# Moving the indirect DMA issues of GpSimd between the steps of a selective scan

**Profile.** One profiled execution on the slowest core, in us unless ns is written; L12 is line 12 of the kernel. 1 busy time (PEld: TensorE's weight loads), 2 busy tenths in 40 slices (PEclk: granted clock), 3 DMA queues, 4 the chain that ended last, 5 costly groups with the idle time before them and its releaser, 6 DMA issues. The chain is left out here.

```text
span 1158.1 us, 14155 instructions
## 1 busy us (share of the span) xinstructions
PE 1041.4 (90%) x4364; PEld 613.1 (53%) x4364; DVE 831.3 (72%) x997; ACT 686.1 (59%) x1408; POOL 745.0 (64%) x351
## 2 busy tenths in 40 slices
PE   8978899999889889888988986768999999999995
PEld 3333353444435435334443532423788898999895
DVE  7879999999999999999999999999341111111111
ACT  2767669758758767875864873554544444444441
POOL 5876676679769858868976976796334433333333
PEclk9989999999999999999999997888999999999998
DMA  2323632722633453372273345366279887888772
GB/s 56 88 96 90 176 89 93 199 91 90 181 104 112 124 148 116 94 200 83 97 182 102 124 119 153 103 175 173 58 180 205 195 211 186 192 197 209 191 175 23
DMA packets 103755, 158.60 MB, mean 137 GB/s; under 512 B 11922, under 2 KB 83042, under 8 KB 103680
## 3 DMA queue, kind: packets, MB, share of 16 engines
q1 hardware_dynamic: 85680, 127.62, 37.5%
q0 software_dynamic: 18000, 30.08, 14.0%
HBM read 126.06 MB, written 18.21 MB: 125 GB/s over the span
## 5 line engine op out<-in xcount | busy, mean ns | idle before, releaser
L684 POOL TENSOR_TENSOR hc<-hst,c_bc 128x1536 f32<-128x1536 f32 x126 | 433.2, 3438 | 158.7 <-DVE dbu L1692 155.9
L1273 PE MATMUL y_ps<-hc,ident 128*128 128x512 f32 x756 | 386.9, 653 | 87.3 <-POOL hc L684 87.1
L978 ACT ACTIVATE decay_ps<-delta,a_neg 128x512 f32<-128x512 f32 (+1 forms) x384 | 246.4, 679 | 217.1 <-DVE hst L1676 175.4
L1273 PEld LDWEIGHTS y_ps<-hc,ident 128*128 128x128 f32 x756 | 147.2, 205 | 290.0 <-issue 165.1
L1676 DVE TENSOR_TENSOR_SCAN hst<-decay_ps,dbu 128x1024 f32<-128x1024 f32 x115 | 263.4, 2290 | 19.6 <-issue 5.8
L1692 DVE TENSOR_TENSOR dbu<-du,b_bc 128x1536 f32<-128x1536 f32 (+1 forms) x128 | 252.2, 1970 | 1.6 <-DVE du L1545 1.2
L716 POOL DMA_INDIRECT out<-ys,token x72 | 111.9, 1554 | 193.2 <-DMA out<-ys,token 88.6
L1105 ACT ACTIVATE xp<-tr,affine 64x256 f32<-64x256 f32 (+3 forms) x160 | 77.5, 536 | 136.2 <-PE tr L1378 135.6
L1400 PE MATMUL hp<-xp,w_sb 64*128 64x256 f32 (+1 forms) x1440 | 152.6, 363 | 0.0
L1667 DVE TENSOR_TENSOR_SCAN hst<-decay_ps,dbu 128x512 f32<-128x512 f32 x118 | 141.3, 1198 | 0.2 <-DVE dbu L1692 0.2
L1400 PEld LDWEIGHTS hp<-xp,w_sb 64*128 64x128 f32 x1440 | 126.4, 188 | 19.9 <-issue 8.1
(11 more groups left out here) (240 smaller groups left out, 1062.8 us busy)
## 6 DMA issues: line engine op xcount, KB each, us to landing
b_bc<-b_scratch SPq DMA_DIRECT2D x64, 512.0 KB, 4.4
c_bc<-c_scratch SPq DMA_DIRECT2D x64, 512.0 KB, 5.4
w_sb<-w SPq DMA_DIRECT2D x40, 576.0 KB, 5.7
w_sb<-w SPq DMA_DIRECT2D x40, 288.0 KB, 4.1
w_sb<-w SPq DMA_DIRECT2D x40, 192.0 KB, 4.0
xt<-lists SPq DMA_DIRECT2D x32, 197.0 KB, 4.6
delta<-du POOLq DMA_DIRECT2D x7, 768.0 KB, 6.8
delta<-sp_one POOLq DMA_DIRECT2D x7, 768.0 KB, 6.0
```

What stands on the lines that cost most here:

```text
L684: nc.gpsimd.tensor_tensor(hc[:, n % HS, :, :], hst[:, n % 2, :, :], c_bc[:, (n // CG) % 2, n % CG:n % CG + 1, :].broadcast_to([P, MT, CH]) ...
L978: nc.scalar.activation(decay_ps[:, m, t:CH], delta[:, s, m, t:CH], ACT.Exp, scale=a_neg[:, m, n:n + 1]).then_inc(decay_ready, 1)
L1273: mm = nc.tensor.matmul(y_ps[:, m, :], ident[:, :], hc[:, n % HS, m, :], start=False, stop=(n == N - 1))
```

**Starting point.**

| what | value |
|---|---|
| time, median of 3 | 1160.63 us (1158.94 to 1160.67) |
| profiled execution | 1159.84 us, span 1158.1 us |
| PE busy | 1041.4 us (90%) |
| DVE (VectorE) busy | 831.3 us (72%) |
| POOL (GpSimd) busy | 745.0 us (64%) |
| `hc` on GpSimd | 126 of 3438 ns mean, idle before them 158.7 us, ended by `dbu` |
| `dbu` on VectorE | 128 of 1970 ns mean |
| row scatters in the lists (L659) | 64 of 1892 ns mean |

**Reference program.**

```
h = W[x]                               # x: 4 x 1024 token numbers, W: 8000 x 192
h = h + mamba(layernorm(h))            # inner width 384, 16 states, conv of 4 taps
h = h + moe(layernorm(h))              # 8 experts, two per token, 192 -> 768 -> 192

# inside mamba, for each of 16 states n, along the sequence:
state[t] = exp(delta[t] * A[n]) * state[t-1] + delta[t] * u[t] * B[t, n]
y[t]    += state[t] * C[t, n]
# inside moe:
out = sum over the two chosen experts of gate * (silu(tokens @ w1) @ w2)
```

**Modification.** The scatters of a chunk are no longer issued one in each of steps 0 to 7, but two behind the `hc` of step 0, one behind 5, two behind 11, one behind 12 and two behind 14; VectorE is then in steps 1, 6, 12, 13 and 15. The last chunk has a list of its own. The last eight of the 32 gathers are issued in chunk 1, in the same places, with a semaphore of their own, which ScalarE waits for in chunk 3.

```diff
--- before.py
+++ after.py
@@ -92,7 +92,9 @@
 CARRIED_FROM = 3
 
 
-SCATTERS = {n: n for n in range(2 * TPC)}
+SCATTERS = {0: (0, 1), 5: (2,), 11: (3, 4), 12: (5,), 14: (6, 7)}
+LAST_SCATTERS = {0: (0, 1), 2: (2, 3, 4), 11: (5,), 12: (6,), 13: (7,)}
+GATHERED_LATE = 2 * TPC
 
 
 def pre_use(c, what):
@@ -189,7 +191,7 @@
         h_zero = sem("h_zero")
         half_ready = sem("half_ready")
         pad_zero = sem("pad_zero")
-        gathered = [sem(f"gathered{k}") for k in range(4)]
+        gathered = [sem(f"gathered{k}") for k in range(5)]
 
 
         ln_w, ln_b = (vec[:, 0:1], vec[0:DH, 1:2]), (vec[:, 2:3], vec[0:DH, 3:4])
@@ -638,8 +640,14 @@
                 nc.gpsimd.tensor_tensor(carry[:, :, :], decay0[:, :, :], dbu0[:, :, :], ALU.add)\
                     .then_inc(carry_ready, 1)
 
+            def gather(g, landed):
+
+                nc.gpsimd.indirect_dma_start(
+                    h_all[:, g, :], None, emb, bass.IndirectOffsetOnAxis(ids_sb[:, g:g + 1].bitcast(U32), 0),
+                    bounds_check=VOCAB - 1, oob_is_err=False).then_inc(landed, 16)
+
             pool.wait_ge(ids_in, 16)
-            for g in range(GT):
+            for g in range(GT - GATHERED_LATE):
                 if g in (0, TPC):
                     pool.wait_ge(h_zero, 1 if g == 0 else 2)
                 if g == 2 * TPC - 1:
@@ -649,9 +657,7 @@
                     layer_norm_power(pool, pre_norm, 1)
                 if g == 3 * TPC + 5:
                     layer_norm_power(pool, pre_norm, 2)
-                nc.gpsimd.indirect_dma_start(
-                    h_all[:, g, :], None, emb, bass.IndirectOffsetOnAxis(ids_sb[:, g:g + 1].bitcast(U32), 0),
-                    bounds_check=VOCAB - 1, oob_is_err=False).then_inc(gathered[min(g // TPC, 3)], 16)
+                gather(g, gathered[min(g // TPC, 3)])
 
             def scatter(c, k):
 
@@ -685,8 +691,11 @@
                                             c_bc[:, (n // CG) % 2, n % CG:n % CG + 1, :].broadcast_to([P, MT, CH]),
                                             ALU.mult).then_inc(hc_ready, 1)
                     if c > 1:
-                        if n in SCATTERS:
-                            scatter(c - 2, SCATTERS[n])
+                        for k in (LAST_SCATTERS if c == NCH - 1 else SCATTERS).get(n, ()):
+                            scatter(c - 2, k)
+                    if c == 1:
+                        for k in SCATTERS.get(n, ()):
+                            gather(GT - GATHERED_LATE + k, gathered[4])
                     if c + 1 < NCH:
                         if n in (9, 11, 12):
                             add_term(c + 1, (9, 11, 12).index(n))
@@ -896,7 +905,9 @@
             def row_sums(c):
 
                 if c == 3:
-                    act.wait_ge(gathered[3], 16 * (GT - 3 * TPC))
+                    act.wait_ge(gathered[3], 16 * (GT - GATHERED_LATE - 3 * TPC))
+                if c == NCH - 2:
+                    act.wait_ge(gathered[4], 16 * GATHERED_LATE)
                 k, uses = pre_use(c - 1, "TB")
                 act.wait_ge(filled[k], uses + 1)
                 settle(act, passed)
```

**Effect.** Slower: a run takes 0.74% more time than it did.

The changed kernel took 1169.19 us (median of 6, 1167.11 to 1170.68) against 1160.51 us: 1.0074 times the kernel before, 95% interval 1.0057 to 1.0092, so 8.7 us slower. The profiled execution took 1167.98 us, its span 1166.2 us.

A forecast was written before the change was run, and what follows sets the result against it. VectorE was taken to set the scan's pace (5.15 us a plain step, 5.97 beside a scatter). Chunks 2 to 6 -7, chunk 7 -4, gathers -5.5 + 3.4 gave -13: 1147 us, 8 in 10 between 1137 and 1157.

The forecast's parts named there:

- a scatter starting together with a `dbu`: Scan steps: such a scatter takes 2.33 us instead of 1.08, hc is late, and the step takes 5.97 us, not 5.15.
- all seven scatters that the forecast counted: Kernel before, chunks 2 to 7: about seven of eight scatters per chunk pay 0.82 us, some 34 us in all.
- The second scatter behind the product of step 0: VectorE's step 1: one scatter fits beside the 1.7 us gate multiply; the second meets the dbu and costs 0.8 us.
- The one beside step 6: VectorE's step 6: the scatter has only tiny work beside it and costs 0.8 us.
- the pair of scatters beside step 12: VectorE's step 12: the pair's second scatter and the DMA issue behind it (0.88 us) make hc 1.7 us late.
- steps 13 and 15: VectorE's steps 13 and 15 of the scan: scatters placed there were claimed to be nearly free.
- the first decays of even chunks: Even chunks: the ln term, issued later, holds the first decays, which started 6.86 us after it; another 1.5 us.
- The eight gathers moved into chunk 1: Ahead of GpSimd's first hc: eight fewer gathers remove about 5.5 us; in chunk 1 they cost 3.4 at collisions.
- Chunk 7: Last chunk: three scatters beside the first table, three beside find_top, choose and find_slots; 4 us saved.
- The way to the slower side: Chunks 1 to 6: paired scatters and accumulating DMAs delay hc and first decays some 3 us more each; 1166 us; slower 0.06.

**Why the prediction was wrong.**

The forecast was 1147 us, 13 us faster; measured were 1169.2 us, 8.7 us slower.

The main cause is a wait on a DMA's landing. GpSimd issues three accumulating DMAs a chunk (the exp, the minus and the ln term of `delta`), each waiting until the one before has landed; the minus term goes out behind the product `hc` of step 11, the ln term behind that of step 12. The change puts two scatters ahead of the minus term and one ahead of the ln term. The minus term is then issued 4.0 us late (at 503.87 us in chunk 4, where the product ahead of it ends at 499.9), and it lands 9.6 us after its issue instead of 6.0 at the median. GpSimd stands 4.31 us ahead of issuing the ln term, the product behind it is late, and step 14 of the scan takes 8.5 us instead of 5.15: 19.7 us over chunks 1 to 6. With the accumulating DMAs issued ahead of the scatters, nothing else changed, the kernel took 1146.94 us. With the ln term moved a step later, and with it the first decays that follow it, step 14 took 5.15 us and the kernel 1151.03 us.

Point by point:

- That a scatter starting together with a `dbu` costs a step 0.82 us was right. Where scatters were taken away the steps fell from 5.97 to 5.15 us; steps 3, 5, 6, 8 and 9 gave back 20.9 us in chunks 2 to 6.
- That this holds for all seven scatters that the forecast counted was wrong for step 4. It took 6.71 us without a scatter, as it did in chunk 0 before, where the trace already showed 1.65 us idle until ScalarE's decay. ScalarE's work for the next chunk, with two table loads, sets steps 3 and 4 together: 11.98 us with the scatters in chunk 4, 11.85 without. Two scatters sat there nearly for free. In chunks 2 to 6 step 4 lost 3.6 us where 4.1 of gain were forecast, a miss of 7.7 us.
- The second scatter behind the product of step 0 was to cost 0.8 us in every chunk; it cost nothing in chunks 2, 4 and 6 and 0.6 us in 3 and 5. The one beside step 6 cost 0.8, as forecast.
- That the pair of scatters beside step 12 makes `hc` 1.7 us late was nearly right: step 13 took 1.8 us more in chunks 3 to 6, 1.5 us a chunk over chunks 2 to 6.
- That steps 13 and 15 are nearly free, the scatter of step 13 among them, is the step that failed. The forecast counted the time to issue the accumulating DMA (0.88 us) but not the wait in front of the next one, and it took the landing time as fixed. It did carry the later issue to the first decays of even chunks (1.5 us there, for VectorE's step 15; it took 0.8 and 1.3 us more in chunks 4 and 6, and none in chunk 2), and so used the landing for one reader and missed it for the one a step earlier. Step 14 cost 16.3 us more in chunks 2 to 6, where about nothing was forecast.
- The eight gathers moved into chunk 1 were to remove 5.5 us and to cost 3.4 in chunk 1. The gain was 5.7 us, the cost 6.8, as step 14 of chunk 1 too waits for the landing (3.4 us). With the gathers back ahead of the first product the kernel took 1167.97 us, about the same.
- Chunk 7 was to give 4 us and gave 1.7. Three scatters beside the table, and those beside `find_top` and `choose`, were free as said. The last one, behind the product of step 13, was not: with it the three short products that follow ran 1.2 us later, a VectorE multiply of 64 elements was held until they had ended, and step 14 there took 10.75 us instead of 7.73. With that scatter moved away, the step took 7.73.

The way to the slower side was named (paired scatters and accumulating DMAs that make the products and the first decays late by 3 us more a chunk: 1166 us), with a chance of 0.06. Its size came, 3.4 to 3.5 us in each of chunks 1 and 3 to 6 and 2.7 us in chunk 2, but the work itself was not what made the product late: with the same work between the same products, and only its order changed, the kernel took 1146.94 us. That this is the number forecast for the change is chance. In its chunks 2 to 6 steps 4 and 14 came out 12.0 us above the forecast and steps 2, 13 and 15 together 11.6 us below it.

How much of the 4.31 us lies with the later issue, and how much with the longer landing, can be estimated from chunk 4. Issued at 503.87 and landing 6.0 us later, the minus term would have landed at 509.9, and the ln term, 0.6 us behind it as in each of chunks 1 to 6, would have gone out at 510.5, after a wait of 0.9 us. The other 3.4 us are the landing that grew from 6.0 to 9.5 us, and that growth was in no row before. The packets of GpSimd's DMA queue show where it arose: the minus term's first packet moved 4.91 us after the issue instead of 1.47, behind those of the scatter ahead, and from there to the landing it took 4.56 us against 4.54. That one DMA starts late behind another of the same queue is thus the term that the forecast lacked, beside the wait itself.

On the lock between the two engines, the Trainium skill, "SBUF — State Buffer", section "Who interferes with whom", states that a VectorE instruction with two SBUF inputs contends with a GpSimd instruction that reads SBUF, and that issue order decides who blocks. For `dbu` the traces agree: it took 2.56 us instead of 1.73 when it began beside a running product. For the multiply of 64 elements that took 4.00 us the order does not fit, as it is recorded 0.18 us ahead of the first of the products that held it. The same section infers that a `tensor_tensor` does not stall descriptor generation; here the measurement decides otherwise, as the scatter's issue took 2.33 to 2.61 us in the kernel before when it began behind the start of a `dbu`, and 1.0 to 1.1 us when it did not.

**What to carry to other kernels.**

When issues move on an in-order engine, list every wait in front of the instructions they now stand ahead of, and ask for each what it waits for: a DMA that lands late is felt at the next wait on its landing, and everything behind that wait is late with it. Issue a DMA that something waits for soon ahead of those that can wait, since it is both issued later and lands later behind them: here that swap of order took the changed kernel from 1169.2 to 1146.9 us. And before counting a step's saving, look at how long the step takes in a chunk where the cost is absent: chunk 0 already showed that step 4 takes 6.7 us without a scatter.

**What the runs showed of the hardware.**

- The landing of a 768 KB accumulating DMA from GpSimd took 9.6, 9.6, 9.5 and 9.3 us at the median in the four kernels with two scatters (or gathers) issued right ahead of it, and 6.0 to 6.3 us in the three with none. The scatters' own medians were 2.5 to 4.2 us.
- It is the transfer that starts later. With no scatter ahead, the minus term's first packet moved 1.4 to 1.5 us after its issue, in every chunk of every kernel. In chunks 1 and 3 to 6 of the changed kernel it moved 3.6 to 5.1 us after, when the packets of the scatter (or gather) ahead had ended or were about to. In chunk 2, where the second scatter's issue was not stretched (1.01 us), it moved after 1.60 us, and the landing took 7.9 us. Why the packets of a scatter with a stretched issue come so late is not shown. The Trainium skill, "DMA: Bandwidth & Descriptors", section "Queues, rings and completion order", states that the semaphore increment of a DMA lands only after every earlier write of that DMA engine. In chunk 4 that has no visible part in the growth, as the time from first packet to landing was 4.56 us against 4.54 before; in other chunks of the changed kernel that time was up to 6.3 us, and no run here shows whether by this rule.
- A scatter's issue was stretched when it began behind the start of a `dbu` and not when it began ahead of it. One that begins 0.2 us ahead of a `dbu` takes 1.0 to 1.1 us beside it, as at 508.54 in chunk 4 of the changed kernel, with `dbu` at 508.76; one that begins 0.17 us behind it takes 2.45 us, as at 501.45.
- Three GpSimd products without a pause between them held a VectorE multiply of 64 elements from 811.29 to 815.29 us. With one scatter moved away, the same multiply ended 0.08 us behind the first of the three, after 0.31 us.
